# Turning the next batch's matrix at the batch boundary in another order, with all eight VectorE rows turned ahead of the last layer's first sums

**Profiler page.** One profiled execution on the slowest core, in us unless ns is written; L12 is line 12 of the kernel. 1 busy time (PEld: TensorE's weight loads), 2 busy tenths in 40 slices (PEclk: granted clock), 3 DMA queues, 4 the chain that ended last, 5 costly groups with the idle time before them and its releaser, 6 DMA issues.

```text
span 2328.2 us, 30232 instructions
## 1 busy us (share of the span) xinstructions
PE 2155.7 (93%) x10473; PEld 1214.9 (52%) x10520; DVE 1885.6 (81%) x3883; ACT 1300.1 (56%) x1642; POOL 735.7 (32%) x601
## 2 busy tenths in 40 slices
PE   6899988999889998899988999889998899988998
PEld 5258542584426844268442684427744277432863
DVE  2999689995899958999589895898858888699874
ACT  6677246771477715767057661667616675166750
POOL 1800338003370034700356003650036401373022
PEclk9999999999999999999999999999999999999999
DMA  7620565206652066420764207632176222661000
GB/s 272 229 37 1 91 211 178 37 1 100 219 161 37 1 107 232 141 37 1 131 229 121 37 5 145 236 95 37 16 159 235 70 37 33 167 231 32 1 1 10
DMA packets 567531, 239.88 MB, mean 103 GB/s; under 512 B 539990, under 2 KB 540884, under 8 KB 553428
## 3 DMA queue, kind: packets, MB, share of 16 engines
q1 hardware_dynamic: 567380, 237.95, 39.6%
HBM read 233.57 MB, written 18.87 MB: 108 GB/s over the span
## 4 chain that ended last, share of the span: by engine, by line
PE 60%; DVE 26%; issue 6%; POOL 3%; ACT 2%; DMA 2%; POOLq 0%; DVEq 0%
PE ps L539 20%; DVE work L1014 11%; PE ps L551 10%; PE ps L553 10%; PE ps L552 10%; DVE work L990 6%; DVE adjT L1005 3%; PE ps L655 3%; PE ps L565 2%; POOL rstd L1275 2%; DMA rows<-in_adj 2%; PE ps L643 1%; PE ps L575 1%; DVE xa L983 1%; PE ps L501 1%
## 5 line engine op out<-in xcount | busy, mean ns | idle before, releaser
L1146 DVE TENSOR_TENSOR adj_lo<-adjT,adj_hi 128x1024 fp32r<-128x1024 f32 x512 | 614.1, 1223 | 70.7 <-PE ps L553 35.9
L859 ACT ACTIVATE adj_hi<-adjT 128x1024 fp32r<-128x1024 f32 x512 | 541.0, 1060 | 171.4 <-PE ps L553 171.4
L1275 POOL TENSOR_TENSOR rstd<-var,neghalf 128x4 f32<-128x4 f32 (+1 forms) x136 | 139.6, 1027 | 1437.7 <-DVE var L977 1350.1
L551 PE MATMUL ps<-adj_hi,msg_hi 128*128 128x512 f32 x1024 | 408.8, 399 | 1.0
L553 PE MATMUL ps<-adj_hi,msg_lo 128*128 128x512 f32 x1024 | 399.1, 390 | 0.0
L552 PE MATMUL ps<-adj_lo,msg_hi 128*128 128x512 f32 x1024 | 398.9, 390 | 0.0
L788 ACT ACTIVATE ps<-ps 128x1024 f32<-128x1024 f32 x256 | 259.1, 1015 | 165.4 <-PE ps L515 165.3
L1014 DVE SCALAR_TENSOR_TENSOR work<-ps,work 128x1024 f32<-128x1024 f32 x256 | 305.8, 1222 | 25.4 <-ACT ps L788 18.1
L1291 POOL TENSOR_TENSOR work<-rows,adjT 128x1024 f32<-128x1024 f32 x128 | 305.6, 2387 | 51.4 <-DMA rows<-in_adj 43.3
L833 ACT ACTIVATE work<-ps 128x512 f32<-128x512 f32 x96 | 57.2, 596 | 472.2 <-PE ps L539 409.4
L575 PE MATMUL ps<-work,xs 128*64 128x512 f32 x1024 | 260.3, 610 | 8.9 <-ACT xs L808 8.9
(11 more groups left out here) (101 smaller groups left out, 2332.7 us busy)
## 6 DMA issues: line engine op xcount, KB each, us to landing
rows<-in_adj SPq DMA_DIRECT2D x108, 1024.0 KB, 4.9
rows<-in_adj SPq DMA_DIRECT2D x80, 512.0 KB, 5.7
rows<-in_adj SPq DMA_DIRECT2D x112, 256.0 KB, 4.6
relaid<-in_adj SPq DMA_DIRECT2D x56, 256.0 KB, 5.1
rows<-relaid SPq DMA_DIRECT2D x14, 768.0 KB, 4.3
work<-in_adj SPq DMA_DIRECT2D x28, 256.0 KB, 4.3
xa<-in_x SPq DMA_DIRECT2D x32, 128.0 KB, 2.5
half_sums<-work SPq DMA_DIRECT2D x256, 0.5 KB, 2.1
```

The costliest lines, as they stand in the source:

```text
L551: pe.matmul(ps[:, g, :], msg_hi[:, k, :], adj_hi[:, h, o, :], start=(k == 0), stop=False)
L859: act.activation(adj_hi[:, n % HI_SLOTS, :, :], piece(n), ACT.Copy).then_inc(hi_ready, 1)
L1146: dve.tensor_sub(adj_lo[:, n % LO_SLOTS, :, :], piece(n), adj_hi[:, n % HI_SLOTS, :, :].bitcast(fp32)).then_inc(lo_ready, 1)
L1275: pool.tensor_tensor(dst, base, neghalf[:, 0:cols], ALU.pow).then_inc(done, 1)
```

**Timings so far.**

| what | value |
|---|---|
| time, median of 3 runs | 2333.86 us (2332.99 to 2335.46) |
| profiled execution, its own time | 2329.95 us |
| its span in the trace | 2328.2 us |
| granted TensorE clock, mean | 0.98 of full speed |
| TensorE busy | 2155.7 us, 93% |
| VectorE busy | 1885.6 us, 81% |
| ScalarE busy | 1300.1 us, 56% |
| GpSimd busy | 735.7 us, 32% |
| VectorE add of `adj` and `adjT`, 128x1024 (L990) | 1281 ns mean, x136 |
| GpSimd add, 128x1024 (L1291) | 2387 ns mean, x128 |
| VectorE weighing of half a tile (L1014) | 1222 ns mean, x256 |
| GpSimd power for four columns (L1275) | 1027 ns mean, x136 |

**Computes.**

```python
# layer 0: K = 0.5 (adj + adj^T) * sigmoid(U U^T), both sides scaled by rsqrt of its row sums
x = layernorm(x + w_scale * (d[:, None] * K * d[None, :]) @ x)
# layer 1: three times relu(adj @ (h W + b)), then one linear map
x = layernorm(x + gcn(x, adj) * nodemask)
# layer 2: mean over the neighbours, with a map for the node itself
x = layernorm(x + ((adj @ x) * inv_deg) @ W_neighbors + x @ W_self + bias)
# layer 3: adj with the identity added, both sides scaled by rowsum ** -0.5
x = layernorm(x + relu(dinv[:, None] * ((adj + I) @ (dinv[:, None] * x)) @ kernel))
```

**Patch.** VectorE turns tiles 4 and 5 straight behind tiles 6 and 7, ahead of the sums of layer 3; before, they followed the variances of groups 0 and 1. TensorE flips tiles 9, 10 and 11 one step later each in the products of group 3. The sum of a group first applies relu and the scale within PSUM and then adds `xb`, so that `work` is written once; variance and scale have columns of their own for each group, and the normalisations of groups 2 and 3 move behind the sums of group 3. `begin_first_tile` moves ahead of group 3's sum on VectorE (behind group 2's variance) and to group 1 on GpSimd; GpSimd's add for the second tile is issued behind group 2's power, where before it waited for all of layer 3.

```diff
@@ -84,7 +84,7 @@
 
     L3_ORDER = [(0, 0), (1, 0), (2, 0), (0, 1), (1, 1), (3, 0), (2, 1), (3, 1)]
     L3_POST_AFTER = [(2, 2), (3, 2), (3, 10)]
-    FLIP_AFTER = {(2, 14): (8, 10), (3, 2): (10, 11), (3, 6): (11, 12)}
+    FLIP_AFTER = {(2, 14): (8, 9), (3, 2): (9, 10), (3, 6): (10, 11), (3, 10): (11, 12)}
     FIRST_BARE = 12
     DEG_EPS = 1e-12
     LN_EPS = 1e-5
@@ -233,6 +233,7 @@
         ys_ready = sem("ys_ready")
         var_ready = sem("var_ready")
         rstd_ready = sem("rstd_ready")
+        first_added = sem("first_added")
         x_ready = sem("x_ready")
         dve_step = sem("dve_step")
         stored = sem("stored")
@@ -1020,7 +1021,7 @@
                     dve.wait_ge(row_turned, b * len(TURNED))
                 dve.wait_ge(row_loaded[K_slot(T - 1)], K_loaded(b, T - 1))
                 dve.wait_ge(adjT_ready, b * N1 + 2 * (NT - SLOTS))
-                add_columns(0, POOL_COLS, (T - SLOTS) * P)
+                add_columns(0, POOL_COLS, (T - SLOTS) * P).then_inc(first_added, 1)
                 dve.wait_ge(pool_added, b * T + 1)
                 weigh(b, 0, 0)
 
@@ -1226,16 +1227,37 @@
                     for I in range(SLOTS):
                         turn_row(b + 1, I)
                     dve.wait_ge(acc_done, b * ACC_ALL + (ACC_L3 + 2))
-                    for I in RELAID:
+                    for I in (*RELAID, EXTRA, SPLIT):
                         turn_row(b + 1, I)
                 for g in range(NG):
-                    if g == NG - 1 and not is_last:
+                    sum_L3(b, g, result, seen, grp)
+                    variance_L3(g)
+                    if g == 2 and not is_last:
                         begin_first_tile(b + 1)
-                    sum_L3(b, g, result, seen, grp)
-                    variance(yv[g % 2])
-                    if g < 2 and not is_last:
-                        turn_row(b + 1, (EXTRA, SPLIT)[g])
-                    normalise(b, X_L3, g, xb, yv)
+                    if g < 2 or is_last:
+                        normalise_L3(b, g)
+                if not is_last:
+                    normalise_L3(b, 2)
+                    normalise_L3(b, 3)
+
+            def variance_L3(g):
+                lo, hi = g * G, (g + 1) * G
+                for t in range(lo, hi):
+                    last = dve.bn_stats(stats[:, t, :], yv[g % 2][:, t - lo, :])
+                link(last)
+                for t in range(lo, hi):
+                    last = dve.bn_aggr(moments[:, t, :], stats[:, t, :])
+                link(last)
+                dve.tensor_scalar(var[:, lo:hi], moments[:, lo:hi, 1], LN_EPS, None, ALU.add).then_inc(var_ready, 1)
+
+            def normalise_L3(b, g):
+                lo, hi = g * G, (g + 1) * G
+                dve.wait_ge(rstd_ready, b * X_ALL + (X_L3 + g + 1))
+                for t in range(lo, hi):
+                    last = dve.tensor_scalar(xb[:, t, :], yv[g % 2][:, t - lo, :], moments[:, t, 0:1], rstd[:, t:t + 1],
+                                             ALU.subtract, ALU.mult)
+                last.then_inc(x_ready, 1)
+                dve.wait_ge(x_ready, b * X_ALL + (X_L3 + g + 1))
 
             def sum_L1(b, g, result, seen):
                 r = result(X_L1, g, 4 + g % 2)
@@ -1250,9 +1272,9 @@
 
             def sum_L3(b, g, result, seen, grp):
                 r = result(X_L3, g, 3)
-                dve.tensor_mul(yv[g % 2], r, over(grp(dinv, g))).then_inc(post_read, 1)
+                link(dve.scalar_tensor_tensor(r, r, 0.0, over(grp(dinv, g)), ALU.max, ALU.mult))
+                dve.tensor_add(yv[g % 2], r, xb[:, g * G:(g + 1) * G, :]).then_inc(post_read, 1)
                 seen(X_L3, g)
-                link(dve.scalar_tensor_tensor(yv[g % 2], yv[g % 2], 0.0, xb[:, g * G:(g + 1) * G, :], ALU.max, ALU.add))
 
             dve.wait_ge(u_flipped, 2 * NG)
             begin_first_tile(0)
@@ -1295,15 +1317,18 @@
 
                 if b:
                     pool.wait_ge(row_turned, b * len(TURNED))
-                pool.wait_ge(adjT_ready, b * N1 + T)
+                    pool.wait_ge(x_ready, (b - 1) * X_ALL + (X_L3 + 1))
+                else:
+                    pool.wait_ge(adjT_ready, T)
                 add_row(b, 0)
 
+            def begin_second_tile(b):
+
+                pool.wait_ge(first_added, b + 1)
+                add_row(b, 1)
+
             def batch(b, is_last):
 
-                pool.wait_ge(adjT_ready, b * N1 + 2 * (NT - SLOTS + 1))
-                if b:
-                    pool.wait_ge(x_ready, b * X_ALL)
-                add_row(b, 1)
                 for i in range(T):
                     J = T - 1 - i
                     pool.wait_ge(deg_ready, b * T + (i + 1))
@@ -1360,12 +1385,16 @@
                 add_eye(2)
                 add_eye(3)
                 for g in range(NG):
-                    if g == NG - 1 and not is_last:
+                    if g == 1 and not is_last:
                         begin_first_tile(b + 1)
-                    norm(X_L3, g)
+                    pool.wait_ge(var_ready, b * X_ALL + (X_L3 + g + 1))
+                    power(rstd[:, g * G:(g + 1) * G], var[:, g * G:(g + 1) * G], G, rstd_ready)
+                    if g == 2 and not is_last:
+                        begin_second_tile(b + 1)
 
             pool.wait_ge(u_split, 1)
             begin_first_tile(0)
+            begin_second_tile(0)
             for b in range(B):
                 batch(b, b == B - 1)
 
```

**Outcome.** The kernel now needs 1.4% less time.

The kernel after takes 2301.84 us (median of 4 runs, 2295.42 to 2306.14), the kernel before beside it 2334.66 us: a ratio of 0.9858, 95% interval 0.9834 to 0.9882, or 32.8 us less. The profiled execution of the kernel after, the fastest of the four, took 2295.42 us; its span is 2293.6 us, at a mean granted clock of 0.99.

What follows compares the result with a forecast made beforehand. The prediction took VectorE's chain to bound the boundary between batches. Shorter add, covered wait and lifted first tile, against a later turn, give 3.5 us a boundary, 24.5 us in seven: 2309 us, 8 in 10 between 2301 and 2323.

Steps and rivals of the forecast that it cites:

- The bound: At the boundary between batches, VectorE's chain sets the time, not the turn; TensorE idles 7.05 us there.
- The second add's 2.1 us: VectorE's add for the second tile, 3.36 us beside GpSimd's add, loses about 2.1 us once that add moves away.
- The loss by GpSimd's adds: Some loss, given no size, from GpSimd's adds running beside VectorE, set against 3.5 us a boundary.
- lifting the first tile's add and weighing ahead of group 3: In VectorE's chain at the boundary, the first tile's adds and weighing come before group 3, gaining about 2 us.
- The wait for the power: VectorE's wait for GpSimd's power before normalising the last group, covered by group 2's normalisation, gaining 1.1 us.
- The later turn: First sum moves from 1167.2 to about 1172 behind tiles 4 and 5; the turn ends 1 to 2 us later.
- the sum of 3.5 us a boundary: Net gain at each boundary: logits at about 1194 instead of 1197.9; seven boundaries give 24.5 us.
- an earlier start: In layer 0 VectorE has no gaps after the first tiles, so a start earlier by some us stays earlier.
- The strongest way to the other side: Last loads delay GpSimd's second add into group 3's power and normalisation; nothing won, 2341 us; slower had 0.07.

**Why the prediction was right, and which of its steps were not.**

The forecast was 2309 us, with a range of 2301 to 2323 us; the kernel took 2301.84 us. The direction and the place of the gain were right, the size came out 8 us larger than the 24.5 us forecast, and some steps of the sum were not as they had been put down.

**The main cause.** The change made the kernel 32.8 us faster (ratio 0.9858, 0.9834 to 0.9882) because GpSimd's adds for the first two tiles of the next batch no longer hold VectorE in the chain that ends each boundary. Before, the first add (2.36 us) ran into group 2's normalisation, which took 3.01 instead of 0.98 us, and the second (2.79 us) into VectorE's add for the second tile, which took 3.36 instead of 1.22 us: 4.2 us at each of seven boundaries. With these two adds of GpSimd cut to 32 columns, which leaves out the sums of the other columns, and nothing else changed, the kernel before took 2302.83 us, as much as the change (2301.84 us). The Trainium skill, "SBUF — State Buffer", section "Who interferes with whom", has the rule behind it: VectorE and GpSimd share one pair of SBUF ports, and the later of two instructions that need it waits until the other is done. The traces agree: at all seven boundaries the held instructions end 0.0 to 1.1 us behind GpSimd's add, which is no more than their own length away from it (0.17 to 1.22 us), while sums with an operand in PSUM beside such an add keep their 0.42 us.

**The bound was right.** The prediction said that VectorE's chain bounds the boundary, and not the turn. With the turn's new order alone on the kernel before, the time did not move (2334.55 us beside 2336.32 us, ratio 0.9985 to 1.0003), although TensorE's wait for a load of up to 2.3 us was nearly gone: the first sum, now behind two more turned tiles, held TensorE instead.

**The second add's 2.1 us were right.** VectorE's add went from 3.36 to 1.22 us. The loss by GpSimd's adds that the prediction left room for is in the last step of the variance, 0.17 us before: in group 3 it took 1.47 us at the boundary between batches 3 and 4, the worst of the seven (0.20 to 0.99 us at the others).

**One term had the right size and the wrong cause.** The prediction booked about 2 us for lifting the first tile's add and weighing ahead of group 3. In the kernel before they already stood ahead of group 3's sum on VectorE, as the removed lines of the diff show, and as the trace does (add at 1186.73, sum at 1188.48); what moved is group 2's normalisation, which stood in front of them. The 2 us came from this normalisation, which GpSimd's first add no longer holds; the prediction had not read its 3.01 us.

**The wait for the power was a little under-counted.** The prediction had 1.1 us for one wait covered. Two were covered, of 1.12 and 1.13 us, and 0.32 us is left, 1.9 us in all; but the group 3 variance held by GpSimd takes part of it back. With VectorE's old order put back into the kernel after, the stretch from group 2's sum to the logits was 13.4 us at six of seven boundaries, against 12.1 us in the mean: the order is worth about 1.3 us, and in the time it could not be told apart (2297.55 us against 2301.84 us, with overlapping intervals).

**The later turn met its size by other causes.** The prediction had the turn end 1 to 2 us later, because two more tiles are turned ahead of the first sum. In the mean group 2's sum does come 1.7 us later, but the new order alone, put into the kernel before, moved it by only 0.5 us. The other 1.2 us are two terms that were not in the sum: GpSimd's first add, now earlier, holds the last step of group 1's variance (0.5 us in the mean), and at two boundaries the clock fell (3.1 and 1.5 us, 0.7 us in the mean). The prediction had read the one boundary where TensorE's wait for a load was longest (2.25 us, at the others 0.7 to 1.8 us), and there the turn did not end later at all: the last flipped tile is in place 33.9 us after the start of the turn before, and 33.8 us after. That the sum of 3.5 us a boundary met 3.7 us is thus luck in part.

**The term that was missing is TensorE's clock.** The prediction took over an earlier start unchanged, 24.5 us in all. The stretch from the logits to the next turn became 1.6 us shorter by itself, 9.8 us in six stretches. Before, TensorE's granted clock stood at half behind the 7 us of idling at every boundary; after, with 1.5 to 2.4 us of idling, at none. Wherever a trace shows this stretch without any half speed it takes 241.0 to 241.3 us, against 244.4 us in the mean before and 242.8 us after. Transposes put into that idle time on the kernel before, which shorten nothing on the path, made it 6 us faster (2330.21 against 2336.32 us, ratio 0.9963 to 0.9983), though the clock held at only two of seven boundaries.

**The new order of the turn costs time.** With the old order put back into the kernel after (which also puts GpSimd's first add back behind group 1's normalisation), it took 2285.42 us, some 16 us less than the change. Part of that is the clock again: in the new order TensorE waits 2.2 us for the first sum, and in the profiled execution the clock fell behind that wait at two of seven boundaries, 3.1 us at one of them. With transposes in this wait, the kernel after took 2292.68 us, 9 us less, and no boundary showed half speed up to the logits. The other 7 us are not in the boundary's path, which is 37.5 and 37.6 us from the start of the turn to the logits in these two kernels. In their two traces 4.0 us of them lie in the six stretches from the logits to the next turn, where the clock stood at half for 14 us with the old order and for 24 us with the transposes; why it did stays open. On the kernel before the same order cost nothing: TensorE's wait for the first sum was 1.1 to 1.7 us there, and the clock fell behind none of them. In the traces the first of the sum's two instructions ends the wait there, and in the kernel after, with the new form of the sum, the second does, about 0.5 us later; no run takes this form back alone.

**The strongest way to the other side did not come.** It had GpSimd's second add held up by the last loads until it ran into group 3. It did wait 1.4 us for a load and did meet group 3's variance, but that cost 1.3 us there and less at the other boundaries, not the whole gain.

**What to carry to other kernels.**

When two engines share a port, an instruction that takes three times its usual length next to the other engine's work is the first place to look: compare its duration with the same line elsewhere in the trace, and move the other engine's work beside instructions that are not held. A wait that is shortened on TensorE can give more than its length when the clock behind it stays up, as it did here, and a wait that is newly made can cost more than its length. When a change has several parts, undo each alone: here one part carried the gain, and another, the new order of the turn with GpSimd's earlier first add, which looked like the core of it, cost half as much as the change won in the end.

**What the runs showed of the hardware that was not expected.**

Short waits of TensorE are not safe for its clock, nor do they always lower it. In the profiled execution of the kernel after it fell behind the wait for the first sum (2.1 to 2.2 us) at two of seven boundaries, and at six of seven in the kernel that differs from it only in VectorE's later order (1.6 to 2.2 us there). Behind waits for a load it fell at 2.38 and 2.45 us, and not at 1.75 to 2.06 us, in one trace. Executions of one kernel differ with the clock by up to 16 us (2294.54 and 2310.78 us, at mean clocks of 0.993 and 0.982). At the boundaries only VectorE's normalisations, the last step of the variance and its adds from SBUF were held by GpSimd's adds (3.01 instead of 0.98, up to 1.47 instead of 0.17, and 3.36 instead of 1.22 us); the statistics (0.6 us), the sums with an operand in PSUM (0.42 us) and the weighing (1.22 us) kept their times beside them.
